# 20 filler matmuls in place of 14 at the front of an eight-core audio block

### What does this kernel compute?

```python
h = silu(conv1d(xt, w_compress)); h = silu(conv1d(h, w_main, padding=1)); h = conv1d(h, w_expand)
y = layer_norm(h + identity)
y = layer_norm(gelu(y @ w_ff1.T + b_ff1) @ w_ff2.T + b_ff2 + y)
h = max_over_3_tokens(y)                         # (8, 748, 128)
h = h + linear_attention_with_decay(layernorm(h))  # 8 heads, cumulative sums over the tokens
h = h + (shared_swiglu + top2_of_4_in_the_better_group_of_experts)(layernorm(h))
```

### What was edited?

The number of fillers ahead of the first real matmul goes from 14 to 20. The table's entry is read in two places, L403 for chunk 0 and `keep_busy` for chunk 1, and chunk 1 has an entry of its own dict, so only L403 changes. Each filler has 128 x 128 weights and 256 columns, in bf16.

```diff
 BUSY = 256
 FILLS = [
-    dict(compress=14, conv=2, y=5, ff1=3, pool=1, hn=13, ktm=4, cum=5, out=1),
+    dict(compress=20, conv=2, y=5, ff1=3, pool=1, hn=13, ktm=4, cum=5, out=1),
     dict(ff1=7, z=2, pool=27, ln3=5, hn=3, v=6, cum=3, s0=2, out=4, gate=6, e5=4),
 ]
```

### What did one profiled run look like?

How to read it: one execution, slowest core, us unless ns; L and a number is a source line. 1 busy time by engine, 2 the same in 40 slices (tenths; PEclk the granted TensorE clock), 3 DMA queues, 4 the chain that set the end, 5 groups by cost and what they waited for, 6 DMA issues and landing times.

```text
span 96.8 us, 1766 instructions; the slowest of 8 cores (95.5 to 96.8 us)
## 1 busy us (share of the span) xinstructions
PE 90.1 (93%) x617; PEld 69.3 (72%) x617; DVE 59.1 (61%) x189; ACT 49.9 (52%) x153; POOL 35.0 (36%) x63
## 2 busy tenths in 40 slices
PE   6899998999999999999887999999999999999950
PEld 4454786878988575488435598999789789888740
DVE  4601052774999868685499679884734957283281
ACT  5034697556869701931258367356662699044400
POOL 4700303623327934115100042143304395609950
PEclk9999999999999999999999999999999999999999
DMA  1979830000000000000000000000000000000021
GB/s 28 248 175 342 297 137 7 0 0 0 0 3 3 7 0 0 0 0 0 0 7 0 0 0 0 0 7 0 0 3 0 0 3 27 0 27 7 0 71 33
DMA packets 1750, 3.47 MB, mean 36 GB/s; under 512 B 333, under 2 KB 1483, under 8 KB 1613
## 3 DMA queue, kind: packets, MB, share of 16 engines
q1 hardware_dynamic: 1597, 3.31, 12.2%
q10 hardware_dynamic: 144, 0.04, 0.2%
HBM read 2.97 MB, written 0.38 MB: 35 GB/s over the span
## 4 chain that ended last, share of the span: by engine, by line
PE 75%; DVE 10%; ACT 7%; DMA 4%; issue 1%; POOL 1%; DVEq 0%
PE PS L390 7%; PE PS L571 6%; PE PS L715 6%; PE PS L716 5%; PE PS L717 5%; PE PS L666 4%; DMA weights<-wpack 4%; PE PS L671 3%; PE PS L592 3%; PE PS L667 3%; PE PS L685 3%; PE PS L611 2%; ACT squares L738 2%; PE PS L416 2%; PE PS L448 2%; PE PS L427 2%
## 5 line engine op out<-in xcount | busy, mean ns | idle before, releaser
L390 PE MATMUL PS<-busy 128*128 128x256 f32 x75 | 13.5, 307 | 0.0
L335 POOL TENSOR_TENSOR rstd<-var,weights 128x3 f32<-128x3 f32 x6 | 5.4, 898 | 18.9 <-ACT squares L738 18.9
L390 PEld LDWEIGHTS PS<-busy 128*128 128x128 f32 x75 | 10.4, 193 | 2.6 <-issue 2.2
L326 POOL TENSOR_TENSOR w_lo<-split_staged,w_hi 128x384 fp32r<-128x384 f32 x8 | 8.1, 1030 | 6.5 <-DVE w_hi L953 6.5
L715 PE MATMUL PS<-w_hi,h_hi 128*128 128x512 f32 (+1 forms) x26 | 10.1, 388 | 0.0
L716 PE MATMUL PS<-w_lo,h_hi 128*128 128x512 f32 (+1 forms) x26 | 9.8, 375 | 0.0
L717 PE MATMUL PS<-w_hi,h_lo 128*128 128x512 f32 (+1 forms) x26 | 9.7, 374 | 0.0
L883 ACT ACTIVATE scores<-PS,comb 128x128 f32<-128x128 f32 x20 | 5.7, 370 | 6.2 <-PE PS L717 6.2
L571 PE MATMUL PS<-q_own,k 64*128 64x512 f32 x24 | 7.8, 639 | 1.2 <-DVE scores L1035 1.0
L1035 DVE TENSOR_TENSOR scores<-PS,weights 128x512 f32<-128x512 f32 x12 | 7.7, 683 | 0.3 <-PE PS L571 0.2
L1177 DVE SCALAR_TENSOR_TENSOR held<-PS,comb,held 128x128 f32<-128x128 f32 x12 | 4.1, 346 | 5.8 <-PE PS L717 5.8
(11 more groups left out here) (211 smaller groups left out, 221.9 us busy)
## 6 DMA issues: line engine op xcount, KB each, us to landing
split_staged<-wsplit SPq DMA_DIRECT2D x1, 1536.0 KB, 9.9
weights<-wpack SPq DMA_DIRECT2D x1, 705.0 KB, 8.1
out<-held SPq DMA_DIRECT2D x4, 64.0 KB
weights<-wpack SPq DMA_DIRECT2D x1, 225.0 KB, 3.4
x<-x_cm SPq DMA_DIRECT2D x1, 192.5 KB, 3.2
x<-x_cm SPq DMA_DIRECT2D x1, 183.5 KB, 4.7
out<-held SPq DMA_DIRECT2D x1, 63.0 KB
out<-held SPq DMA_DIRECT2D x1, 55.0 KB
```

The costliest lines, as they stand in the source:

```text
L326: TT(w_lo[:, cols], staged[:, cols], w_hi[:, cols].bitcast(F32), ALU.subtract).then_inc(w_low, 1)
L335: TT(rstd[c][:, :], var[c][:, :], w("halfneg"), ALU.pow).then_inc(s["rstd_ready"], 1)
L390: mm(PS[:, CB * c + FREE_BANK[name], 0:BUSY], busy[:, 0:D], busy[:, :], start=True, stop=True)
```

### What were the times without the change?

| what | us |
|---|---|
| time, median of 2 runs | 98.53 (98.52 to 98.55) |
| the profiled execution, its own time | 98.55 |
| its span, slowest core (core 7) | 96.8 |
| spans of all eight cores | 95.5 to 96.8 |
| busy in the span: TensorE matmul | 90.1 (93%) |
| VectorE, ScalarE, GpSimd | 59.1, 49.9, 35.0 |

### What was expected?

The prediction took TensorE's own order in the first microseconds as the bound: 1.35 us of fillers, 0.32 filling a gap, about 1.0 pushed back, half of it lasting. 98.53 + 0.5 gave 99.0 us, range 98.4 to 99.4.

### Did it help?

Run time went up by 0.76%.

| kernel | time, us | ratio to the kernel before | 95% interval |
|---|---|---|---|
| before, 14 fillers | 98.58 median; 98.11 to 98.61 for the six in the ratio | 1 | |
| after, 20 fillers | 99.22 median; 98.94 to 99.37 for those in the ratio | 1.0076 | 1.0058 to 1.0095 |

The change makes the kernel slower by 0.0076 x 98.5 = 0.75 us (0.57 to 0.94). The profiled execution of after took 98.94 us, the lowest of its series and 0.39 us above the profiled one of before, so it shows the place of the loss and less than its mean size.

A forecast was written before the change was run, and what follows sets the result against it.

The forecast's parts named there:

- Nothing later swallows the shift: From the start of L427 to the end: 90.5 us on cores 7 and 1, so a shift there arrives whole.
- The 0.32 us of idle time ahead of the data is filled: Before core 7's first real matmul: six fillers, 1.35 us, fill the 0.32 us gap and push the rest back about 1.0.
- The rise from 1.2 to 2.4 GHz stays where it is: In the first real matmuls: the clock's rise keeps its moment, so more real work falls behind it, at double pace.
- Half of the 1.0 us comes back, a lasting 0.5: In the half-speed real matmuls at the start: of the 1.0 us push, half remains as lasting delay, some 0.5 us.
- Unbroken fillers may bring the rise forward on the slowest core, to 98.2 us: Core 7's start: if the 0.32 us gap delayed the rise, the delay cancels; a still earlier rise leaves 98.2 us.

### Why was the prediction right, and where it was off?

The main cause of the measured outcome: the six added fillers are 6 x 256 columns of array time in TensorE's own order, ahead of all real work. The kernel went from 98.4 to 99.2 us (means of the executions in the ratio, 1.0076, 1.0058 to 1.0095, or 0.75 us). With the same six matmuls cut to one column each it took 98.49 and 98.66 us (ratio 0.9998, 0.9968 to 1.0029; two further executions, of 104.42 and 105.28 us, are taken up below), and with twelve added in place of six the price grew to 1.17 us (0.96 to 1.39). The mean span of a core grew by 0.59 us with the first six and by 0.62 with the next.

- "Nothing later swallows the shift": held. From the start of the residual's projection at L427 to the end it was 90.5 us before and 90.4 after, on the slowest core and on core 1 alike.
- "The 0.32 us of idle time ahead of the data is filled": held in the trace, as no core of after waits there. With the six put behind the data, so that the gap stays, two of four executions took 99.16 and 99.22 us, the same as the change, and two 100.37 and 101.10; what filling it is worth was not resolved.
- "The rise from 1.2 to 2.4 GHz stays where it is": held on the average. Six fillers are 6 x 0.213 = 1.28 us of array time at the lower level and half of it, 0.64, at the upper, and a rise that stays where it is makes them cost the half, as all real work pushed behind it takes half as long there; 0.59 us of mean core span for the first six and 0.62 for the next were measured. By the durations of like matmuls, an estimate, it came between about 3.6 and 6.3 us over the profiled cores of before and between about 4.1 and 6.1 over those of after, so one pair of executions could not have shown a shift of some tenths. The Trainium skill, TensorE: Matmul & The Clock Gate, Part 1, says that what watches TensorE's activity is "free-running", not reset by the kernel's start; these spreads over cores that run the same program agree. The step fails with 8 fillers, where TensorE stood idle for 1.1 us or more and the kernel took 105.05 us.
- "Half of the 1.0 us comes back, a lasting 0.5": right in kind, and a little small. The first real matmul moved by 0.94 us in the mean of eight cores of the profiled pair, as forecast. Of that only 0.20 came back up to L427 there, but a mean of eight cores is uncertain by some 0.4 us. Over all executions in the ratios the mean core lost 0.59 us (0.42 to 0.76), which 0.5 does not contradict; the timed runs of the slowest core gave 0.75 (0.57 to 0.94), which lies above it. The sum took two terms from core 7. The six fillers were put at 1.35 us and last 1.28, as 20 took 4.43 us where 14 took 3.15. The gap of 0.32 us is that of one core; four of eight have one, and its mean over all eight is 0.15. With these two the same sum is (1.28 - 0.15)/2 = 0.57 us, an estimate. The half of 1.28 is also the price on cores that get to the upper level before the real work starts, as core 3 of before, whose first L448 took 0.51 us: there the real work has nothing to give back, but the added fillers themselves run at the upper level.
- "Unbroken fillers may bring the rise forward on the slowest core, to 98.2 us": did not happen. With 26 fillers and no gap on any core the kernel took 99.81 us. The mechanism behind it exists, though: with 8 fillers and gaps of 1.1 us and more the time grew by 6.4 us. And it may act in the executions that the ratio leaves out: with 14 fillers four of 17 took 104.2 to 104.4 us, with 20 none of 12 and with 26 none of 4. That is a sign and not shown; the prediction did not have this rare case.

The forecast of 99.0 us, 98.4 to 99.4, held the 99.22, with the right sign and two thirds of the timed size.

### What carries over to other kernels?

Filler matmuls ahead of the first data are worth what they do for TensorE's clock up to the moment the data lands. Those that run on past it cost, here, 0.10 us for 256 columns, the price of the upper level even where they ran at the lower one, as long as they do not move the rise. A count that ends close to the data can still leave a rare execution in which a core misses the rise: with 14 fillers four of 17 executions took some 6 us more, and with 20 and 26 none of 16 had such a core. If that difference is real, the 14 are faster in most executions and not in the mean of all: 6 us in four of 17 is 1.4 us on average (an estimate), against a price of 0.75. Look at all cores and not at the slowest alone: the core that is slowest in one profile is the one whose clock rose last there, and the gain or loss on it is not that of the next execution; the mean of all core spans over many executions tells the size better. Cutting a filler to one column while its place and count stay tells array time from the cost of the instructions, though it also takes away what the columns do for the clock.

### What did the runs show of the hardware?

- **The granted clock of the profile does not show this rise.** Core 7 of before reads 1.000 over its span and 1.00 from 4.2 to 6.3 us, although its first L448 took 0.87 us there and a like one later 0.52; the level has to be read from the duration of like matmuls. The Trainium skill, TensorE: Matmul & The Clock Gate, Part 1, warns that the trace events of TensorE's activity monitor have been seen to be unreliable on trn2. These rows fit that, but nothing here shows that the column is made from those events.
- **A missed rise is very dear, and comes in steps.** With 8 fillers in every profiled or timed execution the cores fell in two groups, spans of 96.9 to 98.3 us and of 102.0 to 103.4, with rises at about 8.6 and at about 20 us on the cores shown. Between 4 and 20 us core 2 ran matmuls with hardly a pause and stayed at 1.2 GHz. What keeps it there is open.
- **One core alone can miss it with 14 wide fillers.** In the profiled execution of the kernel with six narrow ones behind the 14, core 2 did, at a gap of 0.40 us, with a span of 102.6 us against 95.5 to 96.4 on the others. The timeline of TensorE, core 2 and then core 5 (L449 is the L448 of the other kernels):

```profile
0.78 3.28 PE L405 MATMUL PS<-const-float32-0.0 128*128 128x256 bf16 x20 [0.78 <-PEq L1279]
4.47 0.87 PE L449 MATMUL PS<-x,weights 128*64 128x384 f32 x1 [0.40 <-DMA weights<-wpack]
...
12.10 1.65 PE L434 MATMUL PS<-weights,conv_out 65*128 65x128 f32 x6
...
19.64 0.85 PE L390 MATMUL PS<-busy 128*128 128x256 f32 x3
20.42 0.55 PE L487 MATMUL PS<-y,weights 128*64 128x192 f32 x4
```

```profile
0.78 3.15 PE L405 MATMUL PS<-const-float32-0.0 128*128 128x256 bf16 x20 [0.78 <-PEq L1279]
4.37 0.51 PE L449 MATMUL PS<-x,weights 128*64 128x384 f32 x1 [0.45 <-DMA weights<-wpack]
```

Core 5 had the longer gap and was at the upper level at once, so the gap alone does not decide; on core 5 the rise had come before the gap, as its fillers took 3.15 us and not 3.28. No core with 20 or 26 fillers ahead of the data had a rise later than about 6.6 us in the traces here, where the fillers ran without a gap.

The times on record say more of how often it happens. Of 17 executions with 14 fillers four took 104.2 to 104.4 us, and one 108.25, with no core spans on record; in the two of the four whose spans are on record, one and two cores are some 6 us longer than the others, each at a granted clock of 0.998 or more. With six narrow fillers behind the 14, two of four executions have such cores. With 20 fillers none of 12 has one, and with 26 none of 4. The single long execution with 20, 109.05 us, is something else: all four cores of one die show a granted clock of 0.82 to 0.93. The counts are small and no run was made to test them, so that the six added fillers guard against a missed rise is a sign and not shown.
